# Two of four convolution chunks moved from TensorE to ScalarE and VectorE, with a new placement of the unit's pieces

**Trace summary.** The page is one execution under the profiler, slowest core; times in us unless marked ns, Lnnn a source line. Parts: engine busy times, 40 slices in busy tenths (PEclk is TensorE's granted clock), DMA queues, the critical chain, the costliest instruction groups (busy, mean ns, idle before and its releaser), DMA issues.

```text
span 2220.2 us, 68119 instructions
## 1 busy us (share of the span) xinstructions
PE 2057.7 (93%) x26550; PEld 1246.7 (56%) x26550; DVE 1742.0 (78%) x2900; ACT 1604.7 (72%) x3482; POOL 1776.1 (80%) x1696
## 2 busy tenths in 40 slices
PE   7999999999999999999999999999998888889896
PEld 3555555555555555555555555555555546788864
DVE  3898889898988888989898888898989885444456
ACT  5887778787877786868686868686868645566637
POOL 2897889888988889898989898989898983555554
PEclk8999999999999999999999999999999999999998
DMA  3332333333333333333333333333333454576568
GB/s 89 92 105 73 107 99 109 98 107 99 108 99 107 99 101 103 106 102 100 102 108 102 97 99 104 93 116 92 111 94 100 131 183 119 175 234 189 175 206 284
DMA packets 152700, 267.43 MB, mean 120 GB/s; under 512 B 26424, under 2 KB 65340, under 8 KB 151998
## 3 DMA queue, kind: packets, MB, share of 16 engines
q1 hardware_dynamic: 136878, 220.88, 34.1%
q0 software_dynamic: 14784, 42.16, 5.3%
q10 hardware_dynamic: 720, 0.05, 0.0%
HBM read 205.62 MB, written 57.39 MB: 118 GB/s over the span
## 4 chain that ended last, share of the span: by engine, by line
PE 50%; ACT 19%; DVE 14%; issue 10%; POOL 6%; DMA 1%; ACTq 0%; another core or an unknown queue 0%; SPq 0%; POOLq 0%; DVEq 0%
DVE h L1211 11%; PE g_ps L1003 9%; PE y_ps L964 9%; ACT h L734 6%; PE banks L1904 6%; POOL hc L656 5%; PE work L1055 4%; PE work L1052 4%; PE work L1069 3%; PE work L1114 2%; PE banks L1911 2%; PE banks L1954 2%; PE banks L1893 2%; ACT b_steps L750 2%; PE work L1025 1%
## 5 line engine op out<-in xcount | busy, mean ns | idle before, releaser
L656 POOL TENSOR_TENSOR hc<-h,c_rep 128x512 f32<-128x512 f32 x1024 | 1295.3, 1289 | 195.6 <-DVE h L1211 64.4
L1211 DVE TENSOR_TENSOR_SCAN h<-g_ps,carry,h 128x512 f32<-128x512 f32 x1024 | 1272.0, 1272 | 26.2 <-POOL y_gated L616 7.5
L734 ACT ACTIVATE h<-dt,a_mat 128x512 f32<-128x512 f32 x1024 | 696.5, 714 | 88.1 <-POOL hc L656 48.3
L1003 PEld LDWEIGHTS g_ps<-b_steps,x_conv_rows 64*64 64x64 f32 x16384 | 475.0, 134 | 272.3 <-issue 198.1
L1003 PE MATMUL g_ps<-b_steps,x_conv_rows 64*64 64x128 f32 x16384 | 545.3, 273 | 16.0 <-DVE h L1211 15.4
L964 PE MATMUL y_ps<-hc,dg_inv 64*64 64x512 f32 x2048 | 505.0, 611 | 2.8 <-DVE y_gated L1218 1.3
L965 PE MATMUL y_ps<-hc,dg_inv 64*64 64x512 f32 x2048 | 504.3, 611 | 0.0
L964 PEld LDWEIGHTS y_ps<-hc,dg_inv 64*64 64x64 f32 x2048 | 141.8, 137 | 234.9 <-issue 184.5
L1694 POOL DMA_INDIRECT y_planes<-gathered,home x144 | 140.1, 973 | 133.4 <-DVE gathered L2133 110.5
L1202 DVE TENSOR_TENSOR g_ps<-g_ps,minus_u 128x16 f32<-128x16 f32 x512 | 87.7, 171 | 196.3 <-PE g_ps L1003 195.3
L1904 PE MATMUL banks<-gathered,w_now 128*128 128x128 f32 x1152 | 157.7, 280 | 36.2 <-ACT w_now L1763 26.5
(11 more groups left out here) (273 smaller groups left out, 2635.1 us busy)
## 6 DMA issues: line engine op xcount, KB each, us to landing
c_rep<-bc_rows SPq DMA_DIRECT2D x512, 256.0 KB
gathered<-slot_rows SPq DMA_DIRECT2D x144, 129.5 KB
gathered<-y_planes SPq DMA_DIRECT2D x32, 512.0 KB, 8.4
w_up<-in_x_t SPq DMA_DIRECT2D x16, 512.0 KB, 6.4
x_raw<-in_x_tok SPq DMA_DIRECT2D x16, 512.0 KB, 5.0
out<-x_t SPq DMA_DIRECT2D x16, 512.0 KB, 3.2
x_t_rows<-y_gated SPq DMA_DIRECT2D x15, 512.0 KB, 5.3
x_t<-x_t_rows POOLq DMA_DIRECT2D x12, 512.0 KB
```

Of the source, the lines that this page charges most:

```text
L656: nc.gpsimd.tensor_tensor(hc[:, at_all % HCS], h[:, at_all % SLOTS], c_rep[:, at % CS], ALU.mult).then_inc(hc_ready, 1)
L734: nc.scalar.activation(h[:, (ITEMS * u + m) % SLOTS], dt[:, c], ACT.Exp, scale=a_mat[:, c, s:s + 1]).then_inc(factor_ready, 1)
L1003: one = nc.tensor.matmul(g_ps[some, e, r * T + k * P:r * T + (k + 1) * P], x_rows[rows, c, k, some], steps_of, start=True, stop=True)
L1211: nc.vector.tensor_tensor_scan(slot, du, slot, carry[:, batch(u), c, s:s + 1], ALU.add, ALU.mult).then_inc(scanned, 1)
```

**Starting point.**

- time, median of 3 runs (lowest to highest): 2220.65 us (2217.24 to 2222.94)
- the profiled execution's own time: 2222.07 us
- its span in the profile: 2220.2 us
- TensorE (PE), busy in the span: 2057.7 us, 93%
- VectorE (DVE): 1742.0 us, 78%
- GpSimd (POOL): 1776.1 us, 80%
- ScalarE (ACT): 1604.7 us, 72%
- mean granted TensorE clock: 0.977

**Computes.**

```python
xz = x @ in_proj_w.T + in_proj_b                 # x: (4, 2048, 256)
x_in, z = jnp.split(xz, 2, axis=-1)              # 512 channels each
x_pad = jnp.pad(x_in, ((0, 0), (D_CONV - 1, 0), (0, 0)))
x_conv = sum((x_pad[:, k:k + L, :] * conv_w[None, None, :, k] for k in range(D_CONV))) + conv_b
x_conv = jax.nn.silu(x_conv)
x_dbl = x_conv @ x_proj_w.T                      # -> dt, B and C of the scan
...
h = A_bar * h + B_bar * xt[..., None]            # 16 states for each channel, step by step in time
y = jnp.einsum('bds,bs->bd', h, Ct) + D * xt
...
x = _layernorm(x + y_gated @ out_proj_w.T + out_proj_b)
x = _layernorm(x + shared_expert(x) + two_chosen_experts(x))
```

**Modification.** Chunks 2 and 3 are convolved without TensorE. ScalarE writes the first tap with the bias into a new buffer in SBUF, `conv_sum`; VectorE adds the other three taps with one instruction per tap and chunk, six in a unit; ScalarE's SiLU reads the sum and writes `x_conv` by blocks of time, in one instruction for each of the two chunks. The tiles c2 and c3 and their evictions (two ScalarE instructions per unit) are gone. Of the eight `make_steps` of a unit, ScalarE now makes four where it made five, and VectorE four where it made three. The rows of the projection weights for these chunks are laid out accordingly. Every placement table (unit, first unit, prologue) has new numbers; a few are shown.

```diff
-BY_SCALAR = (1, 3, 4, 5, 6)
+BY_SCALAR = (2, 3, 6, 7)
...
+        conv_sum = sb("conv_sum", [P, 2, T])
...
-        NEXT = ["c0", "c1", "c2", "c3", "low", "bc", "e", "d0", "d1", "T0", "T1"]
+        NEXT = ["c0", "c1", "low", "bc", "e", "d0", "d1", "T0", "T1"]
...
-        A_AT = [m + -3 for m in range(ITEMS)]
+        A_AT = [m + -2 for m in range(ITEMS)]
...
-        STEPS_AT = [52, 52, 60, 61, 61, 75, 80, 85]
-        SCATTER_AT = (3, 7, 8, 9, 12, 13, 15, 19)
-        ADD_RELU_AT = (59, 60, 25, 26)
-        EXP_AT = (49, 15)
+        STEPS_AT = [51, 57, 60, 60, 60, 65, 74, 85]
+        SCATTER_AT = (1, 4, 10, 12, 17, 18, 21, 23)
+        ADD_RELU_AT = (55, 59, 8, 25)
+        EXP_AT = (49, 8)
         SUMS_AT = (17, 20)
+        CONV_AT = (16, 25)
+        TAP_AT = (16, 25, 27, 31, 32, 33)
+        CONV_FIRST, TAP_FIRST = (21, 24), (10, 15, 17, 17, 17, 22)
         SILU_AT = 35
...
-        C_AT = [4 * (n // 2) + n % 2 + -12 for n in range(2 * QUADS)]
+        C_AT = [4 * (n // 2) + n % 2 + -11 for n in range(2 * QUADS)]
...
+            def begin_conv(u, c):
+
+                n, nq = u + 1, (u + 1) % 2
+                act.wait_ge(halo_moved, count(n, 2, 1))
+                x_taken(act, n, (c,))
+                wait(act, x_conv_ready, count(n - 1, 2, 2) )
+                nc.scalar.activation(conv_sum[:, c - 2], x_in[:, c, 0:T], ACT.Identity, scale=taps[:, c, 0:1],
+                                     bias=b_conv[:, c:c + 1]).then_inc(conv_begun, 1)
+
+            def silu_conv(u, half):
+
+                n, nq = u + 1, (u + 1) % 2
+                if half == 0:
+                    two = x_conv[nq][:, half:half + 2]
+                    one = nc.scalar.activation(two, two, ACT.Silu)
+                else:
+                    if u > 0:
+                        emptied_all(act, u - 1, ["T2", "T3"])
+                    for c in (2, 3):
+                        one = nc.scalar.activation(by_time(x_conv[nq][:, c]), conv_sum[:, c - 2].rearrange("p (r k t) -> p r k t", r=2, k=KB), ACT.Silu)
+                one.then_inc(x_conv_ready, 1)
...
+            def add_tap(u, at):
+
+                k, c = at // 2 + 1, 2 + at % 2
+                n, nq = u + 1, (u + 1) % 2
+                if k == 1:
+                    dve.wait_ge(conv_begun, count(n, 2, c - 1))
+                    x_taken(dve, n, (c,))
+                    dve.wait_ge(halo_moved, count(n, 2, 1))
+                else:
+                    dve.wait_ge(tap_added, count(n, 2 * (TAPS - 1), at - 1))
+                so_far = conv_sum[:, c - 2]
+                nc.vector.scalar_tensor_tensor(out=so_far, in0=x_in[:, c, k:k + T], scalar=taps[:, c, k:k + 1], in1=so_far,
+                                               op0=ALU.mult, op1=ALU.add).then_inc(tap_added, 1)
...
+                for at, place in enumerate(TAP_FIRST if u < 0 else TAP_AT):
+                    if place == m and u < UNITS - 1:
+                        add_tap(u, at)
```

More of the change, by code:

```diff
@@ L273, in mamba @@
         x_conv_ready = sem("x_conv_ready")
+        conv_begun = sem("conv_begun")
+        tap_added = sem("tap_added")
         gate_ready = sem("gate_ready")
@@ L326, in mamba @@
         ALSO_NEXT = ['Y2', 'Y3']
-        NEXT = ["c0", "c1", "c2", "c3", "low", "bc", "e", "d0", "d1", "T0", "T1"]
+        NEXT = ["c0", "c1", "low", "bc", "e", "d0", "d1", "T0", "T1"]
         OWN = ["d2", "d3", "T2", "T3", "r0", "r1", "r2", "r3", "z0", "z1", "z2", "z3"]
-        FIRST_OF = ("c0", "c2", "d0", "d2", "r0", "r2")
+        FIRST_OF = ("c0", "d0", "d2", "r0", "r2")
         ROUTING = ["o0", "o1", "t0", "t1", "lg", "pf"]
-        PLACE = [("x2", 0), ("T2", 1), ("d2", 2), ("d3", 2), ("c0", 6), ("c1", 6), ("x1", 8), ("x0", 9), ("T3", 11), ("z3", 11),
[3 rows of a table removed]
-        A_AT = [m + -3 for m in range(ITEMS)]
+        PLACE = [("T2", 0), ("d2", 2), ("d3", 2), ("c0", 3), ("c1", 3), ("x0", 10), ("o0", 11), ("o1", 15), ("x1", 16), ("T3", 18),
[3 rows of a table added]
+        A_AT = [m + -2 for m in range(ITEMS)]
         FILL_AT = [2 * f + (-2, -3)[f % 2] for f in range(FILLS)]
@@ L354, in mamba @@
-        C_AT = [4 * (n // 2) + n % 2 + -12 for n in range(2 * QUADS)]
-        CARRY_AT = [4 * q + 5 for q in range(QUADS)]
-        LATER_BY = {'T0': 2, 'T3': 1, 'X2': 1, 'X3': 1, 'bc': 2, 'c0': 1, 'c1': 1, 'c2': 2, 'd0': 2, 'd1': 3, 'd2': 3, 'd3': 2, 'e': 1, 'lg': 1, 'low': 1, 'o0': 3, 'o1': 2, 'r0': 3, 'r1': 3, 'r2': 1, 'r3': 1, 't0': 2, 'x1': 1, 'x2': 1, 'x3': 4, 'z0': 2, 'z1': 2, 'z2': 1, 'z3': 4}
-        PLACE_FIRST = [('x1', 3), ('x3', 7), ('x0', 7), ('x2', 9), ('c0', 15), ('c1', 15), ('c2', 19), ('c3', 19), ('low', 25), ('T0', 30), ('bc', 30), ('d0', 31), ('d1', 31), ('e', 34), ('T1', 38), ('X1', 40), ('X0', 50)]
@@ L358, in mamba @@
-        PLACE_SECOND = [('T2', 1), ('c0', 1), ('c1', 1), ('d2', 6), ('d3', 6), ('z0', 12), ('Y2', 15), ('z3', 16), ('z1', 17), ('z2', 17), ('Y3', 18), ('T3', 21), ('r0', 22), ('r1', 22), ('c2', 26), ('c3', 26), ('low', 35), ('r2', 41), ('r3', 41), ('d0', 45), ('d1', 45), ('X2', 47), ('bc', 48), ('e', 51), ('X3', 52), ('T1', 56), ('X0', 56), ('T0', 58), ('X1', 60)]
-        LATER_SECOND = {'T0': 1, 'T3': 1, 'X0': 3, 'X2': 3, 'Y3': 3, 'bc': 3, 'c2': 4, 'd0': 2, 'd1': 3, 'd3': 2, 'e': 2, 'lg': 5, 'low': 1, 'o1': 6, 'r0': 6, 'r1': 10, 'r2': 2, 'r3': 4, 't0': 4, 't1': 1, 'x0': 1, 'x1': 1, 'x2': 2, 'x3': 5, 'z0': 1, 'z2': 4}
@@ L360, in mamba @@
[L360 to L363, removed]
+        LN_AT = (53, 8)
+        ENDS_AT, BOTH_AT = 58, 49
+        MAX_AT, INDEX_AT, IDS_AT, CHOOSE_AT, CANDIDATES_AT, REDUCE_AT, PLACES_AT, NOTED_AT = 52, 53, 54, 56, 57, 59, 59, 61
@@ new lines, in mamba @@
+        ROOT_AT, NORMALISE_AT = 27, 32
+        X_T_AT, HALO_IN_AT, HALO_OUT_AT = 30, 1, 41
+        SKIP_AT = (22, 24, 44, 42)
+        SKIP_ADD_AT = (29, 44)
+        GATED_AT = (38, 36, 6, 7)
+        TOKENS_AT, ROWS_OUT_AT, BC_OUT_AT, PARTS_AT = 30, 36, 36, 46
+        C_AT = [4 * (n // 2) + n % 2 + -11 for n in range(2 * QUADS)]
+        CARRY_AT = [4 * q + 5 for q in range(QUADS)]
+        LATER_BY = {'T0': 2, 'T1': 1, 'X0': 1, 'X1': 2, 'X3': 1, 'bc': 1, 'c0': 3, 'c1': 4, 'd0': 1, 'd1': 3, 'd2': 1, 'd3': 1, 'e': 1, 'lg': 1, 'low': 2, 'o0': 4, 'o1': 2, 'pf': 1, 'r0': 4, 'r1': 4, 'r2': 4, 'r3': 2, 't0': 2, 't1': 3, 'x0': 2, 'x1': 2, 'x2': 4, 'x3': 1, 'z0': 1, 'z1': 4, 'z2': 4, 'z3': 2}
@@ new lines, in mamba @@
+        PLACE_FIRST = [('x3', 2), ('x0', 5), ('x2', 7), ('x1', 10), ('c0', 11), ('c1', 11), ('T1', 22), ('low', 26), ('d0', 35), ('d1', 35), ('T0', 35), ('bc', 44), ('X0', 52), ('X1', 54), ('e', 56)]
+        PLACE_SECOND = [('d2', 0), ('d3', 0), ('z3', 1), ('T2', 2), ('c0', 3), ('c1', 3), ('Y2', 8), ('T3', 10), ('Y3', 14), ('z0', 17), ('r0', 19), ('r1', 19), ('z1', 25), ('z2', 29), ('low', 35), ('r2', 39), ('r3', 39), ('d0', 45), ('d1', 45), ('X2', 47), ('bc', 48), ('e', 50), ('T0', 51), ('T1', 53), ('X1', 57), ('X3', 58), ('X0', 60)]
@@ new lines, in mamba @@
+        LATER_SECOND = {'T0': 4, 'T1': 4, 'T2': 1, 'T3': 3, 'X3': 1, 'Y3': 6, 'c0': 1, 'c1': 1, 'd0': 1, 'd1': 2, 'lg': 5, 'low': 2, 'o1': 6, 'r0': 8, 'r1': 5, 'r2': 1, 'r3': 2, 't0': 4, 't1': 1, 'x0': 1, 'x1': 1, 'x2': 2, 'x3': 5, 'z0': 1, 'z1': 8, 'z2': 4, 'z3': 1}
+        LATER_FIRST = {'T0': 16, 'T1': 6, 'X1': 6, 'bc': 8, 'c0': 1, 'c1': 10, 'd0': 2, 'd1': 4, 'e': 6, 'x0': 7, 'x1': 2, 'x2': 3, 'x3': 2}
+        STEPS_FIRST = [51, 58, 57, 71, 71, 72, 86, 88]
+        SILU_FIRST, SKIP_ROWS_AT, TURN_AT, FILL_FIRST = (28, 29), 47, 12, 60
@@ L364, in mamba @@
+        EXP_FIRST, LN_FIRST, ENDS_FIRST, BOTH_FIRST = 47, 57, 61, 23
         ORDER, ORDER_FIRST, ORDER_SECOND = ({t: n for n, (t, _) in enumerate(places)} for places in (PLACE, PLACE_FIRST, PLACE_SECOND))
@@ L440, in host, with conv_waits @@
             return u if c >= 2 else u - 1
+        def conv_waits(eng, n, half):
+            if half == 2:
+                eng.wait_ge(tap_added, count(n, 2 * (TAPS - 1), 2 * (TAPS - 1)))
+            else:
+                emptied_all(eng, n - 1, [f"c{c}" for c in (half, half + 1)])
         def due(table, m, u):
@@ L490, in load_down @@
                 if n == 0:
-                    emptied_all(sp, u - 1, [max("c2", "c3", key=ORDER.get)])
+                    emptied_all(sp, u - 1, ["c1"])
+                    conv_waits(sp, u, 2)
                     sp.wait_ge(both_ready, UNITS)
@@ L797, in tile @@
                         act.wait_ge(halo_moved, count(u + 1, 2, 2))
+                    if kind == "X" and c >= 2:
+                        conv_waits(act, u + 1, 2)
                     nc.scalar.activation(x_in[:, c, HALO:], work[:, bank], ACT.Identity,
@@ L896, in weave @@
                     half = 2 * SILU_FIRST.index(m)
-                    emptied_all(act, u, [f"c{c}" for c in (half, half + 1)])
-                    two = x_conv[nq][:, half:half + 2]
-                    nc.scalar.activation(two, two, ACT.Silu).then_inc(x_conv_ready, 1)
+                    conv_waits(act, n, half)
```

(8 more changed lines are left out.)

**Predicted.** TensorE was taken to pace the scanned units; 3.8 us less work per unit would save 57 us over 15 units, and giving back about a third left 40 us, so 2180 us, range 2155 to 2222 us.

**After the run.** New time over old: 1.0076, so slower.

| | before | after |
|---|---|---|
| time, median (lowest to highest) | 2220.68 us of 10 runs (2216.98 to 2224.18) | 2238.44 us of 9 runs (2231.5 to 2241.69) |
| ratio to before, 95% interval | | 1.0076 (1.0063 to 1.0089) |
| span in the profile | 2220.2 us | 2234.9 us |
| last gating by VectorE, end of the scanned units | starts at 1826.09 us | starts at 1840.67 us |
| mean granted TensorE clock | 0.977 | 0.977 |

The account below looks back on a forecast made before the run.

Parts of the forecast that it names:

- a tap costs 0.66 to 1.24 us: VectorE in scanned units: six taps and one more piece of steps add between 4.6 and 8.7 us per unit.
- VectorE's waits for fills have room for the taps: Scanned units: VectorE's waits for TensorE's fills (129.6 us) can take the added work, though taps will hold up some fills.
- 3.8 us of TensorE's work go: Convolution matmuls: half of 7.6 us per unit goes, so TensorE's work falls from 105.8 to 102.0 us.
- the 57 us of the sum: Scanned units: saving over 15 units if TensorE's idle 4.5 us stayed and a unit took 106.5 us.
- the 40 us of the forecast: Scanned units: saving left after giving back about a third, 2.7 us per unit over 15 units.
- TensorE set the pace before: Scanned units of the kernel before: TensorE is the pacing engine, busy 220.65 of 230 us, 96%.
- the prologue and the first two units hardly count: Prologue: TensorE is not full there, so no gain was counted; savings were counted over 15 units.
- ScalarE's work: ScalarE: it loses about as much work as it gains and does not set the pace.
- The rival named in the prediction: Scanned units: taps of 1.24 us or more make VectorE pace, 112 us a unit, 2246 us; slower by over 0.3%: 0.19.

**Why the prediction was wrong.**

**The main cause.** The six taps that the change gave to VectorE read both operands from SBUF, and such an instruction can be held up by GpSimd. In each of thirteen units one tap was held until a line of GpSimd instructions, one right behind the other, had ended: 5.1 us, where a tap beside an idle GpSimd takes 0.7 us. That is 13 x 4.4 = 57 us in which VectorE scanned nothing and GpSimd in the end ran dry too. With the taps replaced by an instruction over the same 512 columns and at the same place that reads one SBUF operand, the kernel took 0.9901 of the kernel before (0.9876 to 0.9926) instead of 1.0076: the waits that the second operand brings account for 1.75% of the time, about 39 us, and turn a gain into a loss. With the taps cut to 16 of 512 columns, both operands kept, the held tap still took 4.88 us and the ratio was 1.0027. Not every two-operand instruction waits for a whole line: in the changed kernel a piece of the steps (products over 512 columns, also with two SBUF operands) got in between two products of a line and took 0.76 us, while GpSimd's next product took 1.73 us instead of 1.27. What decides between the two stays open.

**Step that failed: a tap costs 0.66 to 1.24 us.** The prediction took the lower bound from a product with one operand in PSUM and the upper bound from the mean of an instruction with two SBUF operands (the pieces of the steps), and added 4.6 to 8.7 us per unit for six taps and one more piece of steps. The taps alone took 10.4 us per unit, and VectorE's work rose by 107.9 - 96.0 = 11.9 us. The mean of 1244 ns was no upper bound: it was made of instructions that took 657 ns at the least and 2678 ns at the most, in the kernel before already:

```profile
L1189 DVE TENSOR_TENSOR b_steps<-steps_of,bc_tok x48: 657/1268/2678, 34.0 to 1758.5; 128x512 f32<-128x512 f32 x48
```

The wait of the held tap is what is left of GpSimd's line at that moment, so it depends on where in the line the tap falls. When one instruction of 1.27 us was taken out of the line ahead, the held tap fell from 5.14 to 3.91 us. The steps added some 2 us per unit more: their group rose from 43.3 to 68.4 us in twelve units, with one piece in four new.

**Step that failed: VectorE's waits for fills have room for the taps.** The prediction let the taps run in the time in which VectorE waited for fills, TensorE's matmuls that make the inputs of the scans. That was 12.5 us per unit before, about as much as VectorE's busy time rose. But the waits lasted 1.2 us in the mean and 3.5 us at the longest (129.6 us in 110 of them), so a stop of 5.1 us fits into none. The idle time was used up (149.8 to 26.5 us in twelve units), and the rest of the added work lengthened the unit from 111.8 to 113.2 us.

**Step that was mis-sized: 3.8 us of TensorE's work go.** The convolution's group did fall by 3.8 us per unit (91.7 to 46.5 us in twelve units). TensorE's busy time fell by (1285.98 - 1270.11) / 12 = 1.3 us only, and with the one-operand instructions, in which the taps wait for nothing, by (1285.98 - 1264.93) / 12 = 1.75 us. The records of the two kernels show two reasons. Matmuls run at once and share time: of the convolution's 91.7 us in twelve units, 76.7 us were covered by no other matmul, and 41.4 of the 46.5 us after, so that 2.9 us per unit could go and not 3.8. And the time covered by all other matmuls rose from 1209.4 to 1228.8 us, by 1.6 us per unit (1.2 us with the one-operand instructions); the fills' group alone rose from 407.2 to 420.5 us. Why the rest grew was not tried. Even without the taps' waits the kernel gained 1.0%, about 22 us, not the 57 us of the sum nor the 40 us of the forecast.

**What held.** That TensorE set the pace before fits the rows: it was busy in 1285.98 of 1342.06 us, and VectorE waited for its fills. The start of the third unit moved by 2 us only, so the prologue and the first two units hardly count. ScalarE's work fell by 2.5 us per unit (1033.04 to 1002.93 us in twelve), and no run tests what that was worth. The rival named in the prediction, taps at 1.24 us or more against GpSimd's traffic with VectorE as the pacing engine and a unit of 112 us, was what happened, at 113.2 us a unit; it had been given too little weight. That its 2246 us came so close is in part luck: VectorE's work rose by 11.9 us and not by 8.7, and the gaps left were 113.2 - 107.9 = 5.3 us and not 7.5. The new placement by itself was not the cause: the run with one-operand instructions kept every place and was 1.0% faster than the kernel before. With the old places put back and the convolution moved the kernel took 1.0274 of the kernel before, but there VectorE waited 98.4 us for fills between 460 and 1610 us, against 22.9 in the change. Where a tap stands did count: with the third tap two items earlier the ratio was 1.0022. What the other new places cost or gave was not measured.

The Trainium skill, page "SBUF — State Buffer", section "Who interferes with whom", states that a VectorE instruction with two SBUF inputs contends with a GpSimd instruction that reads SBUF, since its second input comes through a shared read interface, and that one with at most one SBUF input (outside the two-port modes) does not. This case's runs agree: 0.67 to 0.70 us for all 96 one-operand instructions, up to 5.15 us for the taps. The Trainium skill, same page, section "Summary: rules for kernel authors", says that of two such instructions the second to issue is fully blocked until the first finishes. The piece of the steps that took 0.76 us agrees; the tap of 5.13 us waited not for one GpSimd instruction of 1.27 us but for the rest of a line of five, and the measurement decides.

**What to carry to other kernels.**

Before giving VectorE an elementwise instruction, count its operands in SBUF and look at what GpSimd runs beside it: with two, its price can be what is left of GpSimd's unbroken line, whatever its width, so look at the minimum and maximum of such instructions in the trace before and not at their mean. Moving one such instruction can hand its wait to the next: when the third tap was moved two items ahead, it took 0.74 us, but the fourth took 3.8 to 4.3 us, and the kernel gained only about 0.5%. What an engine saves when a group goes can be less than half of the group's busy time (1.3 to 1.75 us of 3.8 here), so take the next engine's added work against the smaller number.

**What the runs showed of the hardware.**

- A two-operand VectorE instruction can be passed over by several GpSimd instructions in a row: third taps of 512 and of 16 columns ended 0.55 and 0.04 us behind the last product of the line (876.70 and 872.10 us), after 5.13 and 4.88 us. It is no rule: in the changed kernel a piece of the steps at 713.27 us got in after one product and took 0.76 us.
- An indirect store of GpSimd can let a tap in: in the change the second tap got in between a product and a store at 869.22 us and took 1.72 us; with the third tap moved right behind it, that tap ran beside the store in 0.74 us.
- Even an addition over 4 columns waited: the sum of the spread, 128x4, took 0.36 to 3.04 us in the kernel after. The one at 858.89 us began 0.2 us before a store of GpSimd ended and still took 1.55 us, until the product behind the store had ended.
- GpSimd lost little itself in the mean, though single products beside a VectorE instruction with two SBUF operands took 1.73 us: its products took 1290 ns before and 1302 ns after over twelve units.
